# Moving the router and the shared expert's turn behind the fourth gate block, and two value banks in the last attention body

### What is the reference?

```python
x = x + tanh(g_xattn[0]) * attention0(...) @ layernorm(x)
x = x + tanh(g_ffn[0]) * ffn0(layernorm(x))
x = x + tanh(g_xattn[1]) * attention1(layernorm(x), ctx)      # 16 heads
x = x + tanh(g_ffn[1]) * ffn1(layernorm(x))                   # 8 experts, top 2

def ffn0(x):                                  # 256 columns, 8 experts of 176, top 2
    shared = (sigmoid(x @ sg.T) * (x @ su.T)) @ sd.T
    weights = softmax(x @ router.T); comb = top-2 of weights, else 0
    he = sigmoid(x @ wg[e].T) * (x @ wu[e].T)           # in bfloat16
    return x + shared + sum_e comb[e] * (he @ wd[e].T)
```

### What does the change do?

On all engines the router, its exponential and the turn of the shared values move from ahead of the gate blocks to behind the block with j = 3 (`LATE`). The gate blocks of ffn0 thereby come one or two pieces earlier. The fold pieces are set one by one between gate blocks, and three of the four output fold pieces stand ahead of the last of VectorE's reciprocals and of the down stage. In the last body, values alternate between banks 7 and 3, the routing of batch 1 and the plan come later relative to the attention pieces, and the transfers of the maxima are issued ahead of more of the weight loads.

```diff
     take(f)
     take(scores)
     take(f)
+    take(fo)
+    take(f, 2)
+    take(fo)
+    take(f, 2)
+    take(fo)
+    spread(f, J0 - 3, fo, 6)
+    take(ks, None)
     take(fo, 3)
-    take(f)
-    take(fo)
-    spread(f, J0 + 1, fo, 5)
-    take(ks, None)
-    spread(f, NE + 2, fo, 4)
+    spread(f, NE + 2, fo, 1)
     take(fo, None)
...
     take(heads[1])
     take(a)
+    spread(a, 1 + NP + 1, w, 2)
+    take(a)
     take(heads[1], None)
-    spread(a, 1 + NP + 1, w, 2)
     take(heads[2])
-    take(a, 2)
+    take(a, 3)
     take(heads[2])
     take(a, 2)
     take(heads[2], None)
     take(a)
     take(p, None)
-    take(a, 2)
...
-            return bank[(7, 4)[pr % 2 if b < B - 1 else 0]]
+            return bank[(7, 4 if b < B - 1 else 3)[pr % 2]]
...
-            for k in range(7, 13):
+            for k in range(7, 10):
                 load_w1(k)
             for n in range(2):
                 maxima_in(B - 1, n)
-            queries_in(B - 1, 2)
-            maxima_in(B - 1, 2)
-            for k in range(13, 16):
+            for k in range(10, 13):
                 load_w1(k)
-            queries_in(B - 1, 3)
-            maxima_in(B - 1, 3)
-            for k in range(16, 18):
+            for n in range(2, 4):
+                queries_in(B - 1, n)
+                maxima_in(B - 1, n)
+            for k in range(13, 18):
                 load_w1(k)
...
@@ ScalarE, ffn0: exponential of the router and copies of the turned values, now in copy_hs()
                     yield
+                    if j == LATE:
+                        copy_hs()
+                        yield
...
@@ TensorE, ffn0: the turn, now in turn_hs()
                     done(ins, "gu_ready")
                     yield
+                    if j == LATE:
+                        turn_hs()
+                        yield
...
@@ TensorE, values of attention 1
-                        pe.wait_ge(S_["ctx_ready"], m - 1 if b < B - 1 else m)
+                        pe.wait_ge(S_["ctx_ready"], m - 1)
...
                         if b == B - 1:
-                            pe.wait_ge(S_["ctx_ready"], m)
+                            pe.wait_ge(S_["y_sum"], B)
...
@@ VectorE, ffn0
-                router([bank[(3, 0)[t]][:, 2 * I0:SG] for t in range(T)], b)
-                yield
                 yield
...
                     if j < J0 - 1:
                         yield
+                    if j == LATE:
+                        router([bank[(3, 0)[t]][:, 2 * I0:SG] for t in range(T)], b)
+                        yield
```

More of the change, by code:

```diff
@@ L426, in flamingo @@
         FILLS0 = J0 + NE
+        LATE = 3
         def wait_fill0(pe, b, i):
@@ L883, in ffn0, with copy_hs @@
                 yield
-                act.wait_ge(S_["router_sb"], b + 1)
-                done(act.activation(el[:], lgm[:], ACT.Exp), "router_exp")
                 yield
[L888 to L894, removed]
-                yield
+                def copy_hs():
+                    act.wait_ge(S_["router_sb"], b + 1)
+                    done(act.activation(el[:], lgm[:], ACT.Exp), "router_exp")
+                    act.wait_ge(S_["hsT_ready"], b + 1)
+                    if b >= 1:
+                        act.wait_ge(S_["w_used"], 8 * b)
+                    else:
+                        act.wait_ge(S_["mask_sum"], B)
+                    done(act.activation(hsT[:, 0], bank[0][:, 0:S], ACT.Copy, scale=0.5), "hsT_sb")
+                    done(act.activation(hsT[0:I0 - P, 1], bank[0][0:I0 - P, S:2 * S], ACT.Copy, scale=0.5), "hsT_sb")
                 if b == 0:
@@ L1131, in ffn0, with turn_hs @@
                 yield
[L1132 to L1139, removed]
+                def turn_hs():
+                    pe.wait_ge(S_["hs_ready"], 2 * (b + 1))
+                    pe.wait_ge(S_["router_sb"], b + 1)
+                    for t in range(T):
+                        pe.transpose(bank[0][:, t * P:(t + 1) * P], hs[:, t, 0:P], ident[:])
+                    for t in range(T):
+                        ins = pe.transpose(bank[0][0:I0 - P, S + t * P:S + (t + 1) * P], hs[:, t, P:I0], ident[:])
+                    done(ins, "hsT_ready")
                 pe.wait_ge(S_["fTb_ready"], b + 1)
```

### What does the profiler show before the change?

One profiled execution on the slowest core, in us unless ns is written; L12 is line 12 of the kernel. 1 busy time (PEld: TensorE's weight loads), 2 busy tenths in 40 slices (PEclk: granted clock), 3 DMA queues, 4 the chain that ended last, 5 costly groups with the idle time before them and its releaser, 6 DMA issues.

```text
span 500.3 us, 7933 instructions
## 1 busy us (share of the span) xinstructions
PE 411.3 (82%) x2691; PEld 338.2 (68%) x2691; DVE 324.5 (65%) x772; ACT 234.3 (47%) x515; POOL 135.9 (27%) x140
## 2 busy tenths in 40 slices
PE   1677993859699998898889988776895889999896
PEld 0334583437588777797778977776795768778685
DVE  0889079453899459995579966584432257556695
ACT  1122087324469455695464965532352165443232
POOL 5716000003401147011271011433247260001440
PEclk9999588787789999999999999987998899999899
DMA  6994600047000001010010100322132442311230
GB/s 164 290 346 115 89 2 0 0 132 205 1 23 23 3 17 27 2 44 1 1 43 2 44 1 2 104 64 65 45 114 106 159 126 75 95 44 54 73 107 21
DMA packets 30743, 35.37 MB, mean 71 GB/s; under 512 B 5712, under 2 KB 25792, under 8 KB 30448
## 3 DMA queue, kind: packets, MB, share of 16 engines
q1 hardware_dynamic: 26304, 28.11, 18.7%
q0 software_dynamic: 4400, 6.75, 6.1%
HBM read 25.61 MB, written 7.60 MB: 66 GB/s over the span
## 4 chain that ended last, share of the span: by engine, by line
PE 49%; DVE 26%; issue 7%; ACT 6%; DMA 1%; POOL 1%; another core or an unknown queue 0%; SPq 0%; DVEq 0%; ACTq 0%; POOLq 0%
DVE egh L1728 11%; PE bank L1502 8%; PE bank L1364 7%; PE bank L1526 6%; DVE negm L1809 5%; PE bank L1179 4%; PE bank L1304 3%; ACT Qs L973 2%; PE bank L1343 2%; PE bank L1344 2%; PE bank L1283 2%; PE bank L1128 2%; PE bank L1150 2%; PE bank L1323 2%; PE bank L1165 1%
## 5 line engine op out<-in xcount | busy, mean ns | idle before, releaser
L1728 DVE RECIPROCAL egh<-egh 128x256 bf16<-128x256 bf16 x44 | 76.6, 1741 | 15.1 <-ACT egh L908 15.1
L1364 PE MATMUL bank<-kv,probs 128*128 128x128 f32 x512 | 69.5, 280 | 5.6 <-DVE ctxn L1836 2.7
L1364 PEld LDWEIGHTS bank<-kv,probs 128*128 128x128 f32 x512 | 64.1, 196 | 6.9 <-issue 6.8
L992 ACT ACTIVATE probs<-bank 128x512 f32<-128x512 f32 x64 | 37.0, 588 | 26.3 <-PE bank L1344 25.6
L1809 DVE TENSOR_REDUCE negm<-bank 128x2 f32<-128x512 f32 x64 | 41.5, 685 | 3.5 <-PE bank L1323 3.1
L1343 PE MATMUL bank<-Qs,Kh 128*128 128x256 f32 x128 | 40.3, 335 | 4.0 <-DMA Qm<-negmT 4.0
L743 POOL TENSOR_TENSOR W<-w_in,W 128x512 fp32r<-128x512 f32 x24 | 30.0, 1280 | 44.3 <-issue 34.5
L1323 PE MATMUL bank<-Kh,Qs 128*128 128x256 f32 x128 | 31.7, 338 | 11.4 <-DVE negm L1809 5.1
L1526 PEld LDWEIGHTS bank<-W,hTs 128*128 128x128 f32 x210 | 28.4, 191 | 17.6 <-DVE hTs L1963 12.0
L1526 PE MATMUL bank<-W,hTs 128*128 128x256 f32 (+1 forms) x210 | 33.3, 295 | 7.8 <-DVE hTs L1963 6.6
L732 POOL TENSOR_SCALAR veps<-mv 128x2 f32<-128x2 f32 x12 | 2.7, 226 | 134.2 <-DVE mv L1560 134.2
(11 more groups left out here) (205 smaller groups left out, 882.0 us busy)
## 6 DMA issues: line engine op xcount, KB each, us to landing
Qm<-Qs SPq DMA_DIRECT2D x32, 128.0 KB
xs<-f3A SPq DMA_DIRECT2D x1, 2432.0 KB, 9.7
Qm<-xs SPq DMA_DIRECT2D x19, 128.0 KB, 2.4
ys<-y SPq DMA_DIRECT2D x19, 128.0 KB, 2.0
w_q<-in_wq SPq DMA_DIRECT2D x2, 1024.0 KB, 17.8
w_o<-in_woT SPq DMA_DIRECT2D x1, 2048.0 KB, 10.9
w_in<-in_L_ffn_Wg SPq DMA_DIRECT2D x8, 256.0 KB, 4.2
w_in<-in_L_ffn_Wu SPq DMA_DIRECT2D x8, 256.0 KB, 2.7
```

The lines of the kernel that those rows point to most:

```text
L1364: ins = pe.matmul(bank_v(b, h // 2)[:, at:at + P], pT[:, n % 3, lt, t * P:(t + 1) * P], kv_all[:, frm:frm + P], start=(lt == 0), stop=(lt ...
L1728: done(dve.reciprocal(eg[:, j], eg[:, j]), "e1")
```

### How long did it take before?

| what | before |
| --- | --- |
| time, median of 3 runs | 505.04 us (504.68 to 506.09) |
| the profiled execution's own time | 502.18 us |
| its span | 500.3 us |
| PE busy | 411.3 us (82%) |
| DVE busy | 324.5 us (65%) |
| ACT busy | 234.3 us (47%) |
| POOL busy | 135.9 us (27%) |
| chain of waits, PE | 49% |
| chain of waits, DVE | 26% |
| chain of waits, reciprocal of the sigmoid (DVE L1728) | 11% |

### What was expected?

The prediction took VectorE to bound the fold stage and to run without pause where the router lands in the middle bodies. It summed 505.0 - 5 + 11 - 5 = 506 us, leaning to 506.8 us, range 497 to 512.

### Faster or slower?

Change in run time: +0.45%.

The changed kernel took 506.60 us, the median of 42 runs (504.01 to 512.33); the kernel before, run beside it 42 times, took 505.34 us (499.56 to 509.66). The ratio is 1.0045, with a 95% interval of 1.0026 to 1.0063: slower by about 2.3 us. The medians, which are 1.3 us apart, count every execution, and the ratio only those in the faster of the two states in which this kernel is found. In a later session, on a chip where the kernel before took 509.77 us, ten more runs of the changed kernel gave a ratio of 1.0005 (0.9977 to 1.0034), which is no difference that can be told from noise. The profiled execution took 505.3 us, with a span of 503.5 us.

What follows compares the result with a forecast made beforehand.

Steps and rivals of the forecast that it cites:

- -5 us for the fold stage: Fold stage: last reciprocal about 1 us earlier, and 4 us from output fold pieces no longer interrupting the down stage.
- +11 for the middle bodies: Three middle bodies: router's 2.9 us on a VectorE without pause, TensorE waiting in order; net +11 us in all.
- -5 for the last one: Last body: waits of 3.99 us for the maxima's transfer and 1.99 us for the value bank should go; -5 us.
- frees about 1.7 us of a body: Middle bodies, between TensorE's first scores (191.90) and VectorE's first maxima (194.15): moving the router frees about 1.7 us.
- the fifth gate block of the second body moves from 207.86 to about 215 us: Middle body: this block must follow the extra reciprocal, the output's addition, reciprocal 3 and the router; near 215.
- +3 to +4.5 us a body: Each middle body: net loss after the freed 1.7 us, the router's new cost and some slack; +11 in all.
- The strongest way to the other side: Middle bodies: engines make up the router stall, losing 1 us or less each; about 498 us; faster by over 0.3%: 0.39.

### Why was the prediction right, and which terms were off?

**The main cause.** The change is worth nothing because the router was moved, in the three middle bodies, from a place where it was nearly free into one where two engines wait for it. With the router put back ahead of the gate blocks in these three bodies alone, and all the rest of the change kept, the kernel took 494.80 us, 0.9695 of the kernel before; with it late it took 1.0045 in one session and 1.0005 in another. That is 16 to 18 us lost, against some 17 us that the profiles show gained ahead of these bodies (7.3 us) and in the last body (10.1 us).

The prediction of 506.8 us, a little slower than before, met 506.6 us, and that is luck in part. It had -5 us for the fold stage, +11 for the middle bodies and -5 for the last one, and the profiles have -7.3, +18.2 and -10.1. Each mechanism was there, each size was too small, and the errors cancelled. The +2.3 us of the expert tiles, which the prediction left out, lie within what these tiles vary by from profile to profile (104.15 to 110.05 us).

**Where the router stood before.** The prediction said that moving it away frees about 1.7 us of a body, since the first maxima were waiting for VectorE only that long. The trace of the second body agrees: from the body's first projection to the first maxima it took 11.62 us before and 9.97 us after. The router itself is much shorter in its new place, 2.9 us against 6.8 us. Its last cast took 1.25 us before, beside GpSimd splitting queries, and 0.17 us after, when GpSimd was idle. In the kernel before, GpSimd worked from 186.3 to 198.2 us with a gap from 188.9 to 190.0, and within that gap the router's cast and its product of two inputs took 0.17 us too, while one of the same kind and size right behind the gap took 1.10 us. Of the 6.8 us that left the old place, 5.1 became idle time of VectorE ahead of the first maxima. The Trainium skill, page "SBUF — State Buffer", section "Who interferes with whom", says that VectorE and GpSimd share a port pair as an exclusive lock, which casts and operations with two SBUF inputs can meet; the durations of the router's steps in both traces agree with that, and no run here isolates it.

**What it costs where it stands now.** The prediction said that TensorE, in order, waits for the router, and that the fifth gate block of the second body moves from 207.86 to about 215 us. It came at 213.43, and TensorE stood still for 3.38, 5.54 and 5.54 us in the three bodies. With the turn of the shared values and its copies two gate blocks later and the router in place, the wait in the third body was 1.08 us, and that body recovered 4.3 of its 6.3 us. The 1.9 us that were left hold this wait and the router's own time.

**The term that was mis-sized: +11 us for the bodies, measured +18.2.** The step was "+3 to +4.5 us a body", and the bodies lost 5.4, 6.6 and 6.3 us. It counted the wait and the slack, but not the clock. After the wait of 5.54 us the granted clock was 0.53 for 5 us, where the kernel before ran at 1.00, and TensorE then had little idle time to make that up (it was busy for 16.3 of the next 17 us). Over the three bodies TensorE was busy 5.3 us longer for the same work, which is most of the 7.2 us that the term lacked; its idle time rose by 12.9 us, near the +11. The Trainium skill, page "TensorE: Matmul & The Clock Gate", section "HAM oscillation — how this bites in real kernels", warns that a wait for a transfer between groups of matrix products brings the lower clock back for the work behind it; the trace agrees, here with a wait on another engine instead of a transfer.

**The term of the last body: -5 us, measured -10.1 in the first profile and 9 to 11 us by times.** The step was that TensorE's wait of 3.99 us for the transfer of the maxima and its wait of 1.99 us for the value bank "should go, with smaller ones". They went, but the wait of 3.99 us had left a granted clock of 0.50 over the 5 us behind it, and taking it away gave that back too: TensorE's busy time in the last body fell by 5.5 us for the same work, its idle time by 4.6 us. In a second profile of the changed kernel the last body took 74.91 us, only 4.1 us less than before, since waits at its end were longer (8.19 against 4.56 us, and one of 3.10 us more). With only the order of the transfers put back, the kernel took 8 us more: a wait of 3.72 us, 3.2 us behind it at a granted clock of 0.50, and 1.4 us of a dip of the clock ahead of it, which may belong to this execution alone. The share of the routing of batch 1, which no longer stands among the projections, was not measured.

**The fold stage: -5 us, measured -7.3.** The prediction put the last reciprocal 1 us earlier and gave 4 us to the down stage. The last reciprocal started 2.4 us earlier (84.18 against 86.60), and the down stage and what ends it took 4.9 us less. The clock has a part here too: with the same fold stage but a granted clock of 0.50 instead of 1.00 over 90 to 95 us, in the kernel with the router put back in the middle bodies, the stage ended 3.3 us later. With the fold stage alone put back the kernel took 1.0118 of the kernel before, so 4 to 6 us of its gain reach the end.

**The strongest way to the other side,** that the engines make up the router's stall within each body, was put at 498 us. They didn't: VectorE went idle too, 2.81 us in the second body, since the gate block that it needed stood behind the turn.

### What carries over to other kernels?

A short piece of work is cheap where its engine is ahead and dear where others wait for it in order: before moving it, look at what stands behind it on every engine that waits for its result, and move those waits further back than the work itself. Price a wait of TensorE such as those here (3.7 to 5.5 us) at up to twice its length, by reading the granted clock of the stretch behind a wait of like length in the same trace. Take a combined change apart by stretches of the timeline that start and end at the same work: here three terms of 7, 18 and 10 us stood behind a difference of 2.3 us, and keeping the good two gave 0.9695. Compare TensorE's busy time for the same work as well: here it differed by 5.3 and 5.5 us where the granted clock did.

### What did the runs show of the hardware?

The price of a wait in clock: a wait of 3.72 us for a transfer was followed by 9 us at a granted clock of 0.50, which added 3.2 us to it, by the start of the same value group in two kernels. A wait of 5.54 us for VectorE was followed by 5 us at 0.53.

One stretch varies by itself. Near the end of the last body, while GpSimd issues the 12 scatters of rows, VectorE stands idle ahead of a small reciprocal (4 columns) that nothing in the trace holds back, and ScalarE and TensorE stand with it. Timeline of VectorE in two executions of the changed kernel and in the one with the router early in the middle bodies:

```profile
382.56 0.18 DVE L1849 RECIPROCAL rden<-bank 128x4 f32<-128x4 f32 x1 [3.68 <-remote]
```

```profile
386.37 0.18 DVE L1849 RECIPROCAL rden<-bank 128x4 f32<-128x4 f32 x1 [5.11 <-remote]
```

```profile
372.77 0.18 DVE L1867 RECIPROCAL rden<-bank 128x4 f32<-128x4 f32 x1 [6.55 <-remote]
```

The idle time was 3.67 us before, 3.68 and 5.11 us in the two executions of the changed kernel, and 6.55 us with the router early. TensorE's wait behind it was 4.56 us in the first of these two executions and 8.19 us in the second. What holds the engines is not shown; that it falls together with the scatters in every profile is all that these runs say. It is the main difference between the two executions of the changed kernel, whose last bodies took 68.93 and 74.91 us.
